# Row maxima transposed in fp32 and split into two bf16 parts behind the transpose; a ring of six heads of probabilities

### What does this kernel compute?

```python
def _attn_core(q, k, v, extra_bias=None, causal_bool=False, tril_diag2_additive=False):
    w = einsum('bhqd,bhkd->bhqk', q, k) / sqrt(HD)
    if causal_bool:          w = where(tril(ones), w, neg)
    if tril_diag2_additive:  w = w + where(tril(ones, k=2) == 0, neg, 0)
    if extra_bias is not None: w = w + extra_bias[:, None, None, :]
    return einsum('bhqk,bhkd->bhqd', softmax(w, axis=-1), v)

q, k, v = split(layer_norm(x, ln1_g, ln1_b) @ c_attn_w + c_attn_b, 3)
h = x + merge_heads(_attn_core(q, k, v, causal_bool=True)) @ attn_proj_w + attn_proj_b
q = layer_norm(h, lnx_g, lnx_b) @ q_attn_w + q_attn_b
k, v = split(ctx @ x_kv_w + x_kv_b, 2)
h = h + merge_heads(_attn_core(q, k, v, scorer_logits, tril_diag2_additive=True)) @ x_proj_w + x_proj_b
m = gelu(layer_norm(h, ln2_g, ln2_b) @ fc_w + fc_b)
out = h + m @ mlp_proj_w + mlp_proj_b
```

### What does the change do?

The row maxima of a group are transposed as they are, in fp32, with the fp32 identity. VectorE then writes the cast to bf16 (max_high) and the rest (max_low) out of the PSUM bank, each into a tile of 16 rows, and each has a transfer into its row of q_stack. The maxima buffer is 128 columns wide and cleared at the start. The score products wait for both transfers. The buffer of probabilities holds six heads where it held eight; a head's place is its number modulo six, a key block's columns lie at the same place in both attentions as far as the last tile, and ScalarE waits for the half (pv_half) or the whole of the PV products of the group that had the place before. The rest, shortened here, renames the semaphores of the constants.

```diff
@@ -254,6 +254,8 @@
 MAX_TILES = ((3,), (2,), (1, 0))
 EXP_TILES = ((0,), (1,), (2, 3))
+PROB_HEADS = 6
+
 def widths(kind):
@@ -321,11 +322,10 @@
         k_stack = [[sb(f"k_stack_{k}{h}", [KSTEP, NH // 2, T], BF16) for h in range(2)] for k in range(2)]
         v_ones = [sb(f"v_ones_{k}", [P, TB, VROW]) for k in range(2)]
-        row_max = sb("row_max", [P, 2, GH * TB])
-        max_parts = sb("max_parts", [P, P], BF16)
-        max_rows = sb("max_rows", [2 * GH * TB, P], BF16)
-        WMAX = sum(widths("cross"))
-        probs = sb("probs", [P, 2 * GH, WMAX])
+        row_max = sb("row_max", [P, 2, P])
+        max_high = sb("max_high", [GH * TB, P], BF16)
+        max_low = sb("max_low", [GH * TB, P], BF16)
+        probs = sb("probs", [P, PROB_HEADS, sum(widths("cross"))])
         o_turn = sb("o_turn", [P, T])
         recip = sb("recip", [P, 2, TB, GH])
@@ -341,7 +341,8 @@
         weights_loaded = sem("weights_loaded")
         params_loaded = sem("params_loaded")
         consts_pool = sem("consts_pool")
-        consts_dve = sem("consts_dve")
+        key_split = sem("key_split")
+        row_max_cleared = sem("row_max_cleared")
         ident_made = sem("ident_made")
         late_loaded = sem("late_loaded")
         const_rows_loaded = [sem(f"const_rows_loaded_{turn_}") for turn_ in range(2)]
@@ -358,11 +359,11 @@
         scores_made = sem("scores_made")
         exp_done = sem("exp_done")
         masked = sem("masked")
+        pv_half = sem("pv_half")
         pv_done = sem("pv_done")
         o_copied = sem("o_copied")
-        max_hi = sem("max_hi")
-        max_split = sem("max_split")
-        max_rows_ready = sem("max_rows_ready")
+        max_high_ready = sem("max_high_ready")
+        max_low_ready = sem("max_low_ready")
         recip_ready = sem("recip_ready")
         attn_ready = sem("attn_ready")
         turned = {n: sem(f"{n}_turned") for n in ("t1", "tc", "tx", "t2", "ta1", "ta2")}
@@ -408,7 +409,7 @@
             name, part, _, b, at, g = item
             if name == "MT":
-                return max_rows_ready, at.n * NG + g + 1
+                return max_low_ready, at.n * NG + g + 1
             if name == "ON":
                 return attn_ready, at.n * NG + g + 1
             if name in turned:
@@ -429,12 +430,18 @@
         def prob_cols(kind):
-            at, found = 0, []
+            found = []
             for k in range(TB):
                 w = widths(kind)[TB - 1 - k]
+                first = EXP_TILES[-1][0]
+                at = (sum(widths("cross")[TB - 1 - j] for j in range(min(k, first)))
+                      + sum(widths(kind)[TB - 1 - j] for j in range(first, k)))
                 found.append((at, T - w, w))
-                at += w
             return found
+
+        def prob_slot(at, head):
+
+            return (at.n * NH + head) % PROB_HEADS
         @block.sync
         def _(sp):
@@ -465,7 +472,7 @@
                 keys, loaded = k_stack[n % 2][half], cross_rows_loaded[half]
                 if n == 2:
-                    sp.wait_ge(consts_dve, DVE_CONSTS)
+                    sp.wait_ge(key_split, KEY_STEPS)
                     for r in range(3):
                         sp.dma_start(keys[STACK + r:STACK + r + 1, :, :],
                                      key_parts[0:1, r:r + 1, :].to_broadcast([1, NH // 2, T])).then_inc(loaded, 16)
@@ -525,9 +532,11 @@
                         if n == 1 and name == "k1" and part == 1:
                             constant_rows(1)
                     if name == "MT":
-                        sp.wait_ge(max_rows_ready, at.n * NG + g + 1)
-                        sp.dma_start(q_stack[at.n % 2][g // 2][KMAX:KALL, g % 2 * GH:(g % 2 + 1) * GH, :],
-                                     max_rows[:]).then_inc(max_loaded, 16)
+                        heads = q_stack[at.n % 2][g // 2][:, g % 2 * GH:(g % 2 + 1) * GH, :]
+                        sp.wait_ge(max_high_ready, at.n * NG + g + 1)
+                        sp.dma_start(heads[KMAX:KMAX + 1], max_high[:]).then_inc(max_loaded, 16)
+                        sp.wait_ge(max_low_ready, at.n * NG + g + 1)
+                        sp.dma_start(heads[KMAX + 1:KALL], max_low[:]).then_inc(max_loaded, 16)
                         if at.n == 1 and g == 1:
                             load(late_loaded, (fc_w, w_fc))
                         if at.n == 1 and g == 2:
@@ -589,8 +598,6 @@
                         if part == 0:
                             if at.n < 2:
                                 pe.wait_ge(const_rows_loaded[at.n], 10 * 16)
-                            if at.n == 0:
-                                pe.wait_ge(consts_dve, 1)
                         half, head = head // (NH // 2), head % (NH // 2)
                         queries, keys = q_stack[at.n % 2][half], k_stack[at.n % 2][half]
                         W = widths(at.kind)
@@ -613,7 +620,7 @@
                         head, r = part // TILES, part % TILES
                         if part % GT == 0:
-                            pe.wait_ge(max_loaded, (at.n * NG + g + 1) * 16)
+                            pe.wait_ge(max_loaded, (at.n * NG + g + 1) * 32)
                         half, head = head // (NH // 2), head % (NH // 2)
                         queries, keys = q_stack[at.n % 2][half], k_stack[at.n % 2][half]
@@ -637,8 +644,10 @@
                             head = g * GH + j
                             last = pe.matmul(pv_out[32 * j:32 * j + 32, q0:T],
                                              v_ones[at.n % 2][:, part, head * VW:head * VW + 32],
-                                             probs[:, head % (2 * GH), c0:c0 + w],
+                                             probs[:, prob_slot(at, head), c0:c0 + w],
                                              start=(part == 0), stop=(part == TB - 1))
+                        if part == 1:
+                            last.then_inc(pv_half, 1)
                         if part == TB - 1:
                             last.then_inc(pv_done, 1)
                     if name == "ma":
@@ -653,8 +662,10 @@
                     k += 1
                     d = dense[:, bank, :]
                     if name == "MT":
-                        pe.wait_ge(max_split, at.n * NG + g + 1)
-                        last = pe.transpose(d.bitcast(BF16)[:, 0:P], max_parts[:], ident_b[:])
+                        pe.wait_ge(max_scores_read, at.n * BEATS + (g + 1) * GT)
+                        if at.n == 0 and g == 0:
+                            pe.wait_ge(row_max_cleared, 1)
+                        last = pe.transpose(d[:, 0:P], row_max[:, g % 2, :], ident[:])
                     elif name == "ON":
                         pe.wait_ge(o_copied, at.n * NG + g + 1)
                         for t in range(TB):
@@ -722,13 +733,13 @@
                         is_first[0] += 1
                     if name == "S":
                         head, r = part // TILES, part % TILES
-                        if part % GT == 0:
-
-                            wait(act, pv_done, at.n * NG + g - 1)
+                        if r != 1:
+
+                            wait(act, pv_done if r else pv_half, (at.n * NH + head - PROB_HEADS) // GH + 1)
                         cols_ = prob_cols(at.kind)
                         c0, w = cols_[EXP_TILES[r][0]][0], sum(cols_[kb][2] for kb in EXP_TILES[r])
                         act.wait_ge(scores_made, at.n * BEATS + part + 1)
-                        nc.scalar.activation(probs[:, head % (2 * GH), c0:c0 + w], scores[:, part % EXP_BANKS, 0:w],
+                        nc.scalar.activation(probs[:, prob_slot(at, head), c0:c0 + w], scores[:, part % EXP_BANKS, 0:w],
                                              ACT.Exp, scale=SCALE).then_inc(exp_done, 1)
                     elif name == "PV" and part == TB - 1:
                         act.wait_ge(pv_done, at.n * NG + g + 1)
@@ -783,9 +794,7 @@
             for turn_ in range(2):
                 nc.vector.memset(v_ones[turn_][:], 1.0)
-            nc.vector.memset(max_parts[:], 0.0)
-            dve.wait_ge(ident_made, IDENT)
-            nc.vector.tensor_copy(ident_b[:], ident[:]).then_inc(consts_dve, 1)
+            nc.vector.memset(row_max[:], 0.0).then_inc(row_max_cleared, 1)
             def split_key_bias():
                 dve.wait_ge(params_loaded, 3 * 16)
@@ -836,6 +845,8 @@
                         j, r = part // TILES % GH, part % TILES
                         W = widths(at.kind)
                         dve.wait_ge(max_scores_made, at.n * BEATS + part + 1)
+                        if at.n == 0 and part == 0:
+                            dve.wait_ge(row_max_cleared, 1)
                         c0 = 0
                         for q in MAX_TILES[r]:
                             c = j * TB + q
@@ -844,18 +855,13 @@
                                                            AX.X, ALU.max)
                             c0 += W[q]
                         last.then_inc(max_scores_read, 1)
```

(24 more changed lines are left out.)

### What did one profiled run look like?

One profiled execution on the slowest core, in us unless ns is written; L12 is line 12 of the kernel. 1 busy time (PEld: TensorE's weight loads), 2 busy tenths in 40 slices (PEclk: granted clock), 3 DMA queues, 4 the chain that ended last, 5 costly groups with the idle time before them and its releaser, 6 DMA issues.

```text
span 1181.9 us, 20170 instructions
## 1 busy us (share of the span) xinstructions
PE 1050.8 (89%) x7104; PEld 631.7 (53%) x7104; DVE 795.3 (67%) x1898; ACT 605.6 (51%) x1154; POOL 447.1 (38%) x818
## 2 busy tenths in 40 slices
PE   5677889898899999998899999999899997898877
PEld 2244545464566545674466645674466644564545
DVE  3557657877866877667867777767876777565223
ACT  1135445556654575446654565545654574456422
POOL 5213434535443523435344533435342424224120
PEclk9778989999999999999999999999999999999989
DMA  6893376372344536262254536263253411400000
GB/s 179 102 147 67 90 124 95 54 99 31 60 63 70 72 56 91 38 92 46 53 71 69 73 50 97 38 87 51 47 77 64 61 54 37 60 15 2 9 9 18
DMA packets 58007, 77.28 MB, mean 65 GB/s; under 512 B 11813, under 2 KB 32373, under 8 KB 57846
## 3 DMA queue, kind: packets, MB, share of 16 engines
q1 hardware_dynamic: 57908, 76.00, 41.0%
HBM read 17.45 MB, written 4.19 MB: 18 GB/s over the span
## 4 chain that ended last, share of the span: by engine, by line
PE 61%; DVE 13%; ACT 10%; issue 5%; DMA 5%; SPq 3%; POOL 2%; DVEq 0%; POOLq 0%; ACTq 0%
PE dense L564 17%; PE dense L558 14%; PE pv_out L638 11%; PE scores L624 8%; DVE row_max L842 5%; PE max_scores L604 5%; PE dense L552 3%; DMA k_stack<-parts_k 3%; PE max_scores L607 3%; SPq L523 2%; ACT probs L731 2%; ACT inner L757 2%; DVE rest_k L875 1%; ACT parts_q L753 1%; DVE max_parts L851 1%
## 5 line engine op out<-in xcount | busy, mean ns | idle before, releaser
L731 ACT ACTIVATE probs<-scores 128x512 f32<-128x512 f32 (+3 forms) x768 | 381.0, 530 | 313.9 <-PE scores L624 310.0
L842 DVE TENSOR_REDUCE row_max<-max_scores 128x1 f32<-128x512 f32 (+6 forms) x1024 | 443.9, 481 | 125.3 <-PE max_scores L607 123.6
L1010 POOL TENSOR_SCALAR_AFFINE_SELECT probs<-probs 128x256 f32<-128x256 f32 x512 | 217.9, 444 | 487.1 <-ACT probs L731 486.0
L624 PE MATMUL scores<-q_stack,k_stack 101*128 101x512 bf16 (+6 forms) x1024 | 269.5, 305 | 32.5 <-ACT probs L731 23.2
L604 PE MATMUL max_scores<-k_stack,q_stack 99*128 99x384 bf16 (+5 forms) x768 | 215.3, 281 | 21.8 <-DVE row_max L842 15.4
L607 PE MATMUL max_scores<-k_stack,q_stack 127*128 127x128 bf16 (+2 forms) x1024 | 185.8, 222 | 0.0
L638 PE MATMUL pv_out<-probs,v_ones 128*32 128x512 f32 (+6 forms) x2048 | 167.2, 444 | 0.0
L564 PE MATMUL dense<-mlp_w,inner 128*128 128x256 f32 x512 | 124.0, 389 | 10.0 <-DVE rest_k L875 4.5
L624 PEld LDWEIGHTS scores<-q_stack,k_stack 101*128 101x128 bf16 x1024 | 89.2, 98 | 79.4 <-ACT probs L731 44.4
L607 PEld LDWEIGHTS max_scores<-k_stack,q_stack 127*128 127x128 bf16 x1024 | 92.4, 100 | 69.5 <-issue 37.1
L604 PEld LDWEIGHTS max_scores<-k_stack,q_stack 99*128 99x128 bf16 x768 | 75.9, 99 | 96.7 <-issue 46.3
(11 more groups left out here) (86 smaller groups left out, 1202.3 us busy)
## 6 DMA issues: line engine op xcount, KB each, us to landing
q_stack<-parts_q SPq DMA_DIRECT2D x192, 128.0 KB
k_stack<-parts_k SPq DMA_DIRECT2D x192, 128.0 KB, 6.3
x_in<-in_x SPq DMA_DIRECT2D x8, 512.0 KB, 8.7
x_in<-in_ctx SPq DMA_DIRECT2D x8, 512.0 KB, 9.2
hidden<-in_x SPq DMA_DIRECT2D x8, 512.0 KB, 6.2
out_y<-hidden SPq DMA_DIRECT2D x32, 128.0 KB, 1.7
k_stack<-inner SPq DMA_DIRECT2D x6, 208.0 KB
q_stack<-max_rows SPq DMA_DIRECT2D x64, 8.0 KB
```

Of the source, the lines that this page charges most:

```text
L624: last = pe.matmul(scores[:, part % EXP_BANKS, c0:c0 + w], keys[0:KALL, head, kb * P:(kb + 1) * P], queries[0:KALL, head, q0:T], start=Tru ...
L731: nc.scalar.activation(probs[:, head % (2 * GH), c0:c0 + w], scores[:, part % EXP_BANKS, 0:w], ACT.Exp, scale=SCALE).then_inc(exp_done, 1)
L842: last = nc.vector.tensor_reduce(row_max[:, g % 2, c:c + 1], max_scores[:, part % MAX_BANKS, c0:c0 + W[q]], AX.X, ALU.max)
L1010: nc.gpsimd.affine_select(out=v, in_=v, compare_op=ALU.is_ge, fill=0.0, base=q0 - kb * P + LAST[at.kind], pattern=[[0, 2], [1, P]], channe ...
```

### How long did it take before?

| | |
|---|---|
| time, median of 3 runs | 1188.54 us (1183.14 to 1189.95) |
| span of the profiled execution | 1181.9 us |
| granted TensorE clock, mean | 0.973 |
| PE busy | 1050.8 us (89%) |
| DVE busy | 795.3 us (67%) |
| ACT busy | 605.6 us (51%) |
| POOL busy | 447.1 us (38%) |
| row_max reduces, DVE | 443.9 us, 1024 of them |
| MATMUL of MT, L657 | 14.8 us, 64 of them |
| cast and subtraction of the maxima, L851 and L853 | 29.3 us and 21.2 us, 64 of each |
| copy out of PSUM, L858 | 13.0 us, 64 of them |
| transfer q_stack<-max_rows | 64, 8 KB each |

### What was predicted before the run?

TensorE, busy 1050.8 of 1181.9 us, was taken as the bound. Gains of 11 us against losses of 2.7, 3 and 3 us left 2 to 3 us, perhaps a little more: 1184 us, range 1175 to 1193 us.

### Did it help?

The edit cost 0.81% of the run time.

The kernel after takes 1195.57 us (median of 4 runs, 1194.40 to 1196.72) against 1186.17 us of before (4 runs, 1183.14 to 1189.95; the 1188.54 us given earlier is the median of the first three of them). The ratio is 1.0081, interval [1.0062, 1.010]: slower by 9.4 us. Ratios are taken over all runs of a pair, so they differ a little from the ratio of the two medians. The profiled execution of after spans 1195.0 us, that of before 1181.9 us.

A forecast was written before the change was run, and what follows sets the result against it.

The forecast's parts named there:

- VectorE's relief: Two VectorE instructions leave the path before the transpose: most of a 7.7 us wait goes, reduces gain 4 us; 11 us together.
- the transpose: On TensorE, each of 64 transposes of the maxima takes 272 ns in fp32 against 230 in bf16: 2.7 us lost.
- the held bank: Cast and subtraction from PSUM hold the bank of dense 0.3 us longer; some ten dense products wait: 3 us lost.
- the second transfer: A group's second transfer of maxima is issued some 0.7 us later; four waits and a few new ones cost 3 us.
- the releases of VectorE: VectorE coming some 0.6 us earlier to the reduces that free max_scores: 4 of 15.4 us, perhaps a little more.
- The ring: Six heads of probabilities cost nothing: ScalarE's new waits are for PV products ahead of the needed scores in TensorE's order.
- The way to the other side: Score products delayed 0.2 us in most of 64 groups, no reduce wait saved: 1196 us; slower by over 0.5%: chance 0.15.

### Why was the prediction wrong?

I had forecast 1184 us. The sum behind it was 2 to 3 us of gain: VectorE's relief (11 us) against the transpose (2.7 us), the held bank (3 us) and the second transfer (3 us). From the 1188.54 us that I had for the kernel before, it leads to about 1186 us; I went 2 us lower because I took the releases of VectorE for worth a little more, with no term for it. The kernel took 1195.57 us against 1186.17, slower by 0.81%, interval 0.62% to 1.0%.

**The main cause.** Two parts of the change cost about as much as each other, and nothing pays for them. Added alone to the kernel before, the 64 transposes in fp32 cost 0.43% (5.1 us) and the second transfer of each group 0.48% (5.7 us). The ring of six heads, alone, costs 0.29% (3.4 us). Moving the split behind the transpose, which was to bring the gain, is worth nothing: 0.06% slower, interval -0.03% to 0.15%. Most of what they cost is longer work on TensorE (the transposes) and longer waits with falls of the granted clock behind them (the second transfer).

The parts don't add up, as their sum is 1.26% and the whole is 0.81%. One reason shows in the traces, of which there is one for each kernel: with the ring alone, with the second transfer alone, with the split moved alone and with all together, the granted clock falls to 0.50 for 3.4 us near 222 us, which the kernel before doesn't do, and it costs 1.5 to 1.6 us each time. Each of these parts pays for the fall when it is alone, and the whole pays once.

The transpose acts in every batch, and is shown from both sides: a batch grows from 133.79 to 134.52 us with the fp32 transpose alone, and falls from the 134.56 us of the kernel after to 134.02 us when only the transpose goes back to bf16. It is work: with it alone the mean granted clock of the runs is that of before (0.9730 against 0.9728).

The second transfer acts in the first 320 us, where it alone puts the kernel 5.2 us behind, and largely by the clock: 3.9 of the 5.2 us arise in two groups whose clock is 0.86 and 0.90 where it was 1.00, and the runs' mean clock falls from 0.9722 to 0.9692. By my estimate from these two, 0.0030 of 1185 us, 3.6 of its 5.7 us are lost clock. In the whole change 5.4 of the 8.8 us that are lost in the first 320 us arise in three such groups. The second transfer is shown from one side only. With one transfer in the kernel after, the start lost 5.6 us instead of 8.8, but the time was 1193.9 us against 1184.61, no better. The split behind the transpose makes even a single transfer leave later (TensorE waits 10.3 us for it with only the split moved, 8.8 before, and with only the split moved the kernel is also 3.6 us behind after 320 us), so in the kernel after the two delays overlap; how the loss of the start divides between them stays open.

**The gain on VectorE (11 us): it did not come.** The step said that without the two instructions ahead of the transpose, one of which was held up to 1.9 us beside GpSimd's addition, most of a 7.7 us wait would go and VectorE would come earlier to the reduces. The reading of the long cast was right, and so was it that casts out of PSUM aren't held: they take 267 to 280 ns each. This step failed because the hold moved to the next instruction: 12 casts were held in the kernel before, 12 products are in the kernel after. The GELU products that work from SBUF took 31.2 us instead of 19.5 (normed with inner) and 19.0 instead of 12.5 (rest_q with inner): 18.2 us more. The casts had lost 18.1 us in the same way (29.3 us less 64 times their median of 0.175). TensorE got 5.9 us of waits for max_low for its 7.7 us, and the wait for reduces fell by 0.8 us where I took 4. The trace shows the hold in one product: it starts at 458.78 us, 0.28 us behind an addition of GpSimd, and takes 3.16 us where it took 1.21. The Trainium skill, page "SBUF — State Buffer", section "Who interferes with whom", states the rule: a VectorE instruction with two inputs in SBUF and a GpSimd instruction that reads SBUF block each other, and whichever comes second waits for the whole of the first. The trace agrees: the held product ends 1.07 us behind the addition's end at 460.87 us, near its own undisturbed 1.21 us.

**The transpose (2.7 us): mis-sized, at 6.6 us of work.** I subtracted 230 from 272 ns. The 272 ns are the median of transposes that come four in a row. A lone one in fp32 has a median of 328 ns and a mean of 334, against a mean of 231 in bf16: 103 ns, 64 times. TensorE is busy for 95% of a batch in the middle (254.66 of 269.11 us), so most of this reaches the end: with the fp32 transposes alone 5.1 us did.

**The held bank (3 us): half of what it measured, and it only took the place of the old wait.** TensorE waits 5.9 us, in 7 waits, for max_low, where it had waited 7.7 us, also in 7, for max_parts.

**The second transfer (3 us): the right place, too small.** The wait for the maxima's transfer is 5.0 us longer in the kernel after (13.8 against 8.8), and with the second transfer alone it is 6.3 us longer (15.1). I had left out what follows such a wait: with the second transfer alone the one at 118 us grew from 1.01 to 2.09 us, and for the next 3 us the granted clock was 0.50.

**The ring (nothing): wrong.** I had argued that ScalarE's new waits are for work that stands ahead on TensorE anyway. Indeed no time that ScalarE waits for that work shows in the trace, yet the ring alone takes 1187.44 us against 1184.61. Of the 3.2 us that its profiled execution is longer, 1.6 us arise in the one group at 221 us where the clock falls, and about 0.3 us in each batch. The spread part fits the 438 more instructions, but wasn't separated from the change of addresses; what brings the fall is open.

**The way to the other side that I had named, 1196 us: the number came out by luck.** It had the score products later in most of the 64 groups, by 0.2 us each. TensorE waits for the maxima's transfer in 9 groups and not in most. That no wait for reduces would be saved is nearly right (0.8 us), but the length of the transposes, which cost 5.1 us, was no part of that way.

### What carries over to other kernels?

When an instruction is long because another engine holds it up, ask what stands next in its queue. Here the hold went to the next VectorE instruction that takes two inputs from SBUF, in 12 places of 12, and the time is won only if that one isn't on the path. Price an instruction by rows of the same kind in the same position: a lone transpose isn't one of four in a row. When one engine is busy for 95% of each batch, 0.1 us more on it in each group counts for more than 17 us less on its neighbour, and a second small transfer matters where the consumer is already waiting for the first. Before a small loss is put down to an instruction, compare the granted clock group by group: half of what the ring cost alone stands in one fall of it. A lag at one point isn't a price either: with only the split moved the kernel was 3.6 us behind after 320 us and 1.8 us at the end, as a fall of the clock near 1005 us was shorter.

### What was not expected of the hardware?

- A lone fp32 transpose of 128x128 takes 328 ns (median of 64), one of four in a row 272 ns (median of 256), a lone bf16 one 230 ns.
- A wait of 2.09 us of TensorE was followed by 3 us at the granted clock of 0.50, a wait of 1.01 us at the same place was not. A score product of 101x512 took 0.61 us there instead of 0.39. At another place, near 220 us, the same waits of 1.8 and 0.65 us were followed by 3.4 us at 0.50 with the ring alone or the second transfer alone, and by none in the kernel before: the length of the last wait doesn't decide it.
- SyncE needs 0.55 us and 0.59 us (medians) to issue the two transfers of 4 KB where the one of 8 KB took 0.65 us: half the bytes save almost nothing. The second is issued 0.60 us behind the first, and each lands 1.7 to 1.8 us behind its issue.
- 438 more waits on ScalarE, with which no waiting time shows, came with 0.29 us more in a batch of 133.79 us at the full granted clock; the addresses of the probabilities changed with them.
